# First-layer cross attention: softmax denominators from sums of two steps, with the output weights kept in memory meanwhile

## The chip, the cores and the metric

The kernel runs on one core of one Trainium2 chip. The metric is the device time of one execution in microseconds, the median of several runs; lower is better. Engines are named as in the profile: PE is TensorE (matmuls; PEld its weight loads), ACT is ScalarE, DVE is VectorE, POOL is GpSimd, SP is the queue that issues DMAs.

## The reference: what is computed

The program is a two-layer network (six sub-blocks, each followed by a layer norm). The change touches only the second sub-block, the first layer's cross attention, for 32 sequences of 56 tokens, 16 heads and 1500 keys each:

```python
q_r = jnp.einsum('bshq,hqr->bhsr', q_big, W_qr)
k_r = jnp.einsum('bld,hdr->bhlr', kv_r, W_kr)
scores = jnp.einsum('bhsr,bhlr->bhsl', q_r, k_r)
attn = jax.nn.softmax(scores, axis=-1)
ctx_c = jnp.einsum('bhsl,bld->bhsd', attn, kv_r)
ctx_lat = jnp.einsum('bhsd,hkd->bhsk', ctx_c, w_kc_kv)
...
return ctx @ Wo.T
```

The softmax denominator is the sum of the exponentials over the 1500 keys.

## The kernel before, in words

The stage first makes the queries of all tokens (`q_all`) and the product of the two output matrices (`w3`, 8 KB in each of 128 partitions), then goes through the 32 sequences b, and last multiplies the contexts by `w3` (`project`).

One sequence has 12 chunks of 125 keys, taken two at a time in STEPS = 6 steps, u = 0 to 5. For each chunk PE makes 125 x 896 scores in two halves of 448 columns (`key_scores`, two matmuls per half, L1811 and L1813), ACT takes their exponential into one of four buffers of `b_pt` (`exps`, L1199), and one step later PE multiplies them by the values (`values`, L1829). For the denominators POOL adds the two chunks of a step, 125 x 896, into `b_sum` (`pair_sum`, L1479, two instructions of 448 columns), and PE sums that over the 125 keys by four matmuls with a matrix of ones (L1838), which accumulate over the six steps in PSUM bank 7. There is one `b_sum`, so POOL's next sum waits until PE has read it.

Inside sequence b PE also prepares sequence b + 1. In step 0 it transposes the keys (`key_transposes`), which ACT copies (`keys_out`) and DVE splits (`keys_rest`, L797 and the cast L800). In steps 1 to 4 it computes 21 blocks of scores of 128 query rows (`row_scores`, L1797, k = 0 to 20) whose maxima DVE takes (`maxima`, L805); they share three PSUM banks, so block k waits until reduction k - 3 is done. The blocks are dealt out by hand: 3 at the end of step 1, then 4 between the key scores and 3 after `values` in steps 2 and 3, and the last 4 in step 4. `maxima_rows` (L1803) closes step 4. POOL in between turns the keys of sequence b + 2 in four parts (`turn_keys`, L1448 to L1456), once their DMA has landed.

In step 1 ACT moves the finished context of sequence b - 1 out of PSUM bank 6, and the denominators out of bank 7 (`context_out`); the first `values` of sequence b wait for bank 6. DVE then takes reciprocals (L813), SP spreads them by eight DMAs (L461), and DVE scales the context (`outputs`, L819).

All queues are written by hand in program order, with semaphores; nothing reorders them. The two places that matter here are PE's order within a step and DVE's order around `maxima`.

Of the kernel before, what the change touches and what calls it, by code (L numbers as in the profile page):

```python
# [12 lines left out]
F32 = mybir.dt.float32  # L13
# [5 lines left out]
NSEQ, S, D = 32, 56, 256  # L19
# [15 lines left out]
H = 16  # L35
# [56 lines left out]
def build(nc, a, out, stages=6):  # L92
# [300 lines left out]
    def _(sp):  # L393
# [83 lines left out]
        spread(NSEQ - 4)  # L477
        maxima_to_row(NSEQ - 1, 1)
        for b in range(NSEQ - 3, NSEQ):
            spread(b)  # L480
# [96 lines left out]
    def _(dve):  # L577
# [223 lines left out]

        def maxima(b, j):
            for k in range(ROWS):
                dve.wait_ge(b_rmm.sem, b_rmm.at((ROWS + 3) * b + 2 + k + 1))
                v.tensor_reduce(b_mx3[:, j, k // 3, k % 3:k % 3 + 1], ps[:, k % 3, 0:4 * KP], AX.X, ALU.max  # L805
                                ).then_inc(b_mxd.sem, 1)
            dve.wait_ge(b_mxd.sem, b_mxd.at(ROWS * (b + 1)))
            v.tensor_reduce(b_mx[:, j, :], b_mx3[:, j, :, :], AX.X, ALU.max).then_inc(b_mxc.sem, 1)

        def reciprocals(b):  # L810
# [10 lines left out]
        keys_rest(0, 0)  # L821
        maxima(0, 0)
        dve.wait_ge(xn_rdy.sem, xn_rdy.at(2 * NT))
        keys_rest(1, 1)
        maxima(1, 1)
        keys_rest(2, 0)
        maxima(2, 0)
        reciprocals(0)
        with dve.Fori(0, NSEQ // 2 - 2) as i:
            for j in range(2):  # L830
                b = 2 * i + j + 2
                keys_rest(b + 1, 1 - j)
                maxima(b + 1, 1 - j)
                outputs(b - 2)
                reciprocals(b - 1)
        keys_rest(NSEQ - 1, 1)
        maxima(NSEQ - 1, 1)
        outputs(NSEQ - 4)
        for b in range(NSEQ - 3, NSEQ):
            reciprocals(b)  # L840
            outputs(b)
        with dve.Fori(0, NT // 2) as i:
# [212 lines left out]
    def _(act):  # L1055
# [146 lines left out]
        def context_out(b):  # L1202

            act.wait_ge(b_pv.sem, b_pv.at(STEPS * (b + 1)))
            copy(q_ctx[:, :, bass.ds(S * b, S)], ps[:, 6, 0:CHUNK].rearrange("p (i s) -> p i s", s=S)
                 ).then_inc(b_oev.sem, 1)
            act.wait_ge(b_den.sem, b_den.at(STEPS * (b + 1)))
            if not (isinstance(b, int) and b == 0):
                act.wait_ge(b_rcp.sem, b_rcp.at(b))
            copy(b_ds[:], ps[:, 7, 0:QUART]).then_inc(b_dev.sem, 1)  # L1210

        def sequence(b, nb, nj):
            for u in range(STEPS):
# [188 lines left out]
    def _(pool):  # L1402
# [194 lines left out]
    def _(pe):  # L1597
# [220 lines left out]
        def values(b, u):  # L1818
# [13 lines left out]
            ins.then_inc(b_pv.sem, 1)  # L1832
            pe.wait_ge(b_two.sem, b_two.at(n + 1))
            if u == 0 and not (isinstance(b, int) and b == 0):
                pe.wait_ge(b_dev.sem, b_dev.at(b))
                take_waits()
            for q in range(4):
                ins = mm(ps[32 * q:32 * q + 32, 7, 0:QUART], b_ones[:], b_sum[:, QUART * q:QUART * q + QUART],  # L1838
                         start=u == 0, stop=u == STEPS - 1, skip_group_check=True)
            ins.then_inc(b_den.sem, 1)  # L1840

        def sequence(b, j, nb, first=False):

            for u in range(STEPS):
# [385 lines left out]
```

## Time and profile before

| | us |
|---|---|
| median of 3 runs (2684.38 to 2689.75) | 2688.05 |
| the profiled execution's own time | 2692.76 |
| its span in the profile | 2691.0 |
| the loop over the 32 sequences in the trace | 516 to 1496 |
| one sequence in the middle, L1811 at 976.50 to L1811 at 1007.14 | 30.64 |

Times in the trace count from the start of the span. A timeline row gives the start, the length from the first start to the last end of merged equal instructions, the engine and line, what is written from what, and how many; in brackets the idle time before it and what ended it. Matmuls overlap by a pipeline's depth, so the distance from one start to the next, and not the length, is what a group costs PE. An f32 matmul is recorded twice: x8 are four matmuls.

### The profile page before, as it was taken

The page shows a single profiled execution, that of the slowest core. Times are in us where ns is not written, and L with a number is a line of the kernel's source. Part 1 is how long each engine was busy: PE and PEld are TensorE (multiplying, and loading weights), DVE is VectorE, ACT ScalarE, POOL GpSimd, SP SyncE. Part 2 cuts the span into 40 slices and gives each one's busy share as a digit, 9 for nine tenths or more (in the row PEclk, how much of TensorE's full clock was granted, in tenths as well). Part 3 has the DMA queues.
Part 4 walks back from the last instruction along what each step waited for, and adds up shares of the span by engine and source line. Part 5 has one row for each costly group of instructions (what it writes and reads, how often), then busy time and mean ns, then how long its engine had stood idle before and what let it go on. Part 6 is the DMA issues. An engine that isn't in the chain of part 4 may idle for free. (4 is left out here: it accounts for less than half of the span.)

```text
span 2691.0 us, 48051 instructions
## 1 busy us (share of the span) xinstructions
PE 2433.3 (90%) x14905; PEld 1627.5 (60%) x14905; DVE 1631.8 (61%) x2699; ACT 1129.7 (42%) x2275; POOL 1387.5 (52%) x1230
## 2 busy tenths in 40 slices
PE   6458999699999999999999999888798799999997
PEld 2225666355555555555555654677666688888896
DVE  5867777555566655666555232566545676767565
ACT  4323222355555555555554121233333465545454
POOL 0222555466666666666665100255356465655564
PEclk7567999699999999999999999899779699999998
DMA  1000110000000000000000200000000155555464
GB/s 47 0 0 21 31 31 14 29 16 22 22 21 18 18 21 21 23 18 18 20 21 15 76 0 0 15 0 0 1 1 0 48 162 150 160 149 163 143 174 131
DMA packets 97873, 122.43 MB, mean 45 GB/s; under 512 B 18589, under 2 KB 75641, under 8 KB 97814
## 3 DMA queue, kind: packets, MB, share of 16 engines
q1 hardware_dynamic: 97814, 121.68, 15.8%
q8 instruction: 33, 0.54, 0.1%
q14 instruction: 26, 0.21, 0.0%
HBM read 112.11 MB, written 2.06 MB: 42 GB/s over the span
## 5 line engine op out<-in xcount | busy, mean ns | idle before, releaser
L1199 ACT ACTIVATE b_pt<-ps 125x448 f32<-125x448 f32 x768 | 393.6, 547 | 407.8 <-PE ps L1813 387.3
L1479 POOL TENSOR_TENSOR b_sum<-b_pt 125x448 f32<-125x448 f32 x384 | 431.7, 1144 | 217.1 <-PE ps L1838 197.5
L805 DVE TENSOR_REDUCE b_mx<-ps 128x1 f32<-128x500 f32 x672 | 401.9, 669 | 161.3 <-PE ps L1797 161.3
L1829 PE MATMUL ps<-b_pt,b_kvr 125*64 125x448 f32 x1536 | 331.0, 551 | 12.7 <-ACT q_ctx L1056 12.7
L1811 PE MATMUL ps<-q_all,b_khi 128*125 (+1 forms) x768 | 301.1, 392 | 3.3 <-DMA b_q<-b_mrow 2.4
L1813 PE MATMUL ps<-b_q,b_klo 128*125 128x448 f32 x768 | 281.4, 366 | 0.0
L1568 POOL TENSOR_TENSOR e_gulo<-e_wgu,e_guhi 128x512 fp32r<-128x512 f32 x136 | 190.3, 1399 | 143.3 <-ACT e_guhi L1056 141.4
L1797 PE MATMUL ps<-b_khi,b_q 96*128 96x500 f32 x672 | 255.1, 430 | 5.4 <-DVE b_khi L800 5.4
L797 DVE TENSOR_TENSOR b_klo<-ps,b_khi 64x375 fp32r<-64x375 f32 x128 | 69.9, 546 | 235.2 <-ACT b_khi L1056 233.2
L2088 PE MATMUL ps<-e_xlo,e_guhi 128*128 128x448 f32 x544 | 202.6, 372 | 0.0
L2088 PE MATMUL ps<-e_xhi,e_gulo 128*128 128x448 f32 x544 | 202.5, 372 | 0.0
L2088 PE MATMUL ps<-e_xhi,e_guhi 128*128 128x448 f32 x544 | 202.5, 372 | 0.0
L1829 PEld LDWEIGHTS ps<-b_pt,b_kvr 125*64 125x64 f32 x1536 | 95.8, 136 | 162.5 <-issue 120.9
L1536 POOL TENSOR_TENSOR n_km<-n_kf,n_hm 128x448 f32<-128x448 f32 x128 | 115.7, 936 | 142.7 <-ACT n_kf L1056 142.7
L1573 POOL TENSOR_TENSOR e_dlo<-e_wd,e_dhi 128x256 fp32r<-128x256 f32 x136 | 140.0, 1030 | 79.0 <-ACT e_dhi L1056 79.0
L1811 PEld LDWEIGHTS ps<-q_all,b_khi 128*125 128x125 f32 x768 | 143.6, 187 | 52.9 <-issue 23.7
L1029 DVE TENSOR_TENSOR e_hlo<-e_h,e_hhi 128x448 fp32r<-128x448 f32 x136 | 119.0, 875 | 87.9 <-ACT e_hhi L1056 87.9
L1797 PEld LDWEIGHTS ps<-b_khi,b_q 96*128 96x128 f32 x672 | 120.8, 191 | 84.2 <-issue 39.1
L773 DVE TENSOR_TENSOR a_prod<-ps,a_rope 96x448 f32<-96x448 f32 x256 | 141.7, 613 | 33.7 <-PE ps L1744 25.9
L1813 PEld LDWEIGHTS ps<-b_q,b_klo 128*125 128x125 f32 x768 | 144.5, 188 | 19.1
L1437 POOL TENSOR_TENSOR a_rot<-a_prod 96x448 f32<-96x448 f32 x64 | 73.5, 1149 | 141.9 <-PE ps L1753 97.2
L1056 ACT ACTIVATE e_hhi<-e_h 128x448 fp32r<-128x448 f32 x136 | 78.6, 578 | 134.3 <-DVE e_h L1027 134.3
(270 smaller groups left out, 4763.5 us busy)
## 6 DMA issues: line engine op xcount, KB each, us to landing
e_wgu<-in_W_exp SPq DMA_DIRECT2D x136, 256.0 KB, 2.9
e_tw<-route_rows SPq DMA_DIRECT2D x128, 224.0 KB, 3.3
e_wd<-in_W_exp SPq DMA_DIRECT2D x136, 128.0 KB, 2.5
b_kv<-in_ctx SPq DMA_DIRECT2D x32, 375.0 KB
b_rrep<-b_rec SPq DMA_DIRECT2D x256, 28.0 KB, 1.8
a_wq<-in_Wq SPq DMA_DIRECT2D x16, 128.0 KB, 2.1
a_wo<-in_Wo_T SPq DMA_DIRECT2D x16, 128.0 KB, 2.1
x_tok<-in_x SPq DMA_DIRECT2D x4, 448.0 KB, 6.4
```

Of the source, the lines that this page charges most:

```text
L773: ins = v.tensor_tensor(a_prod[:, q, k, :].rearrange("p (b s) -> p b s", s=S), ps[0:HALFQ, 2 * q + half, 0:CHUNK].rearrange("p (b s) -> p ...
L805: v.tensor_reduce(b_mx3[:, j, k // 3, k % 3:k % 3 + 1], ps[:, k % 3, 0:4 * KP], AX.X, ALU.max).then_inc(b_mxd.sem, 1)
L1029: v.tensor_tensor(e_hlo[:, j, :], e_h[:, j, :], e_hhi[:, j, :].bitcast(F32), ALU.subtract).then_inc(e_hl.sem, 1)
L1199: nc.scalar.activation(b_pt[:, c % 4, CHUNK * g:CHUNK * g + CHUNK], ps[0:KP, 3 + (2 * c + g) % 3, 0:CHUNK], ACT.Exp).then_inc(b_exp.sem, 1)
L1479: ins = p.tensor_tensor(b_sum[:, half], b_pt[:, 2 * u % 4, half], b_pt[:, 2 * u % 4 + 1, half], ALU.add)
L1568: p.tensor_tensor(e_gulo[:, j, :], e_wgu[:, j, :], e_guhi[:, j, :].bitcast(F32), ALU.subtract).then_inc(e_gul.sem, 1)
L1573: p.tensor_tensor(e_dlo[:, j, :], e_wd[:, j, :], e_dhi[:, j, :].bitcast(F32), ALU.subtract).then_inc(e_dl.sem, 1)
L1797: mm(ps[:, r, 0:4 * KP], b_q[0:MROW, nj, 128 * i:128 * i + 128], b_khi[0:MROW, nj, 4 * KP * r:4 * KP * r + 4 * KP], start=True, stop=True) ...
L1811: mm(bank, b_khi[:, j, KP * c:KP * c + KP], q_all[:, :, bass.ds(S * b, S)].rearrange("p (i g) s -> p g i s", g=2)[:, g, :, :], start=True, ...
L1813: mm(bank, b_klo[:, j, KP * c:KP * c + KP], b_q[:, j, CHUNK * g:CHUNK * g + CHUNK], start=False, stop=True).then_inc(b_st.sem, 1)
L1829: ins = mm(ps[64 * g:64 * g + 64, 6, 0:CHUNK], b_kvr[:, c, :], b_pt[:, c % 4, CHUNK * g:CHUNK * g + CHUNK], start=c == 0, stop=c == KC - 1 ...
L2088: ins = mm(ps[:, 2 * w + j, 0:CHUNK], m, x, start=n == 0, stop=n == len(parts) - 1)
```

## The change

The ones-matmuls run in every second step. POOL writes its sum of an even step into one of two new buffers `b_acc` and that of an odd step into `b_sum`; DVE adds `b_sum` to `b_acc` (`add_sums`, 125 x 896, three per sequence); PE multiplies `b_acc` by ones (`denominators`). So 3 groups of four ones-matmuls run per sequence and not 6: in steps 3 and 5, and, for the steps 4 and 5 of the sequence before, in step 1. The three adds stand on DVE: ahead of reduction k = 10 (pair p = 0), after the last maximum (p = 1), and after the next `keys_rest` (p = 2). ACT copies the denominators out in step 2 and no longer in step 1.

`b_acc` takes the place of `w3`, which is therefore stored to DRAM ahead of the loop (SP waits for ACT's last copy into it, POOL's first instruction of the loop waits for the store) and loaded again over the then unused `b_rope` and `b_tmp`, once the keys of the last sequence are turned.

```diff
+    b_acc = sb("b_acc", [KP, 2, NQ])
...
+    w3_again = sb("w3_again", [128, H // 2, D])
...
+        sp.wait_ge(a_prep_ev.sem, a_prep_ev.at(H))
+        sp.dma_start(w3_dram, w3[:]).then_inc(w3_st.sem, 16)
         sp.wait_ge(a_qb.sem, a_qb.at(H * NCH))
...
         maxima_to_row(NSEQ - 1, 1)
+        sp.wait_ge(b_kvt.sem, b_kvt.at(NSEQ))
+        sp.wait_ge(w3_st.sem, w3_st.at(16))
+        sp.dma_start(w3_again[:], w3_dram).then_inc(w3_ld.sem, 16)
...
+        def add_sums(b, p, j):
+
+            dve.wait_ge(b_two.sem, b_two.at(STEPS * b + 2 * p + 2))
+            acc = b_acc[:, (j + p) % 2, :]
+            v.tensor_tensor(acc, acc, b_sum[:], ALU.add).then_inc(b_add.sem, 1)
+
+        def maxima(b, j, first=False):
             for k in range(ROWS):
+                if k == 10 and not first:
+                    add_sums(b - 1, 0, 1 - j)
...
+            if not first:
+                add_sums(b - 1, 1, 1 - j)
...
                 keys_rest(b + 1, 1 - j)
+                add_sums(b - 1, 2, 1 - j)
                 maxima(b + 1, 1 - j)
...
+        def denominators_out(b):
+
+            act.wait_ge(b_den.sem, b_den.at(STEPS // 2 * (b + 1)))
...
                     context_out(b - 1)
+                if u == 2 and not (isinstance(b, int) and b == 0):
+                    denominators_out(b - 1)
                 exps(b, 2 * u + 1)
...
+            dst = b_sum[:] if u % 2 else b_acc[:, (j + u // 2) % 2, :]
...
-                if g == 0 and not (isinstance(n, int) and n == 0):
-                    pool.wait_ge(b_den.sem, b_den.at(n))
+                if g == 0 and u % 2 and not (isinstance(m, int) and m < 1):
+                    pool.wait_ge(b_add.sem, b_add.at(m))
+                if g == 0 and u % 2 == 0 and not (isinstance(m, int) and m < 2):
+                    pool.wait_ge(b_den.sem, b_den.at(m - 1))
...
+        pool.wait_ge(w3_st.sem, w3_st.at(16))
         p.memset(b_ones[:], 1.0).then_inc(b_one.sem, 1)
...
-            pe.wait_ge(b_two.sem, b_two.at(n + 1))
-            if u == 0 and not (isinstance(b, int) and b == 0):
+        def denominators(b, p, j):
+
+            pe.wait_ge(b_add.sem, b_add.at(STEPS // 2 * b + p + 1))
+            if p == 0 and not (isinstance(b, int) and b == 0):
...
             for q in range(4):
-                ins = mm(ps[32 * q:32 * q + 32, 7, 0:QUART], b_ones[:], b_sum[:, QUART * q:QUART * q + QUART],
-                         start=u == 0, stop=u == STEPS - 1, skip_group_check=True)
+                ins = mm(ps[32 * q:32 * q + 32, 7, 0:QUART], b_ones[:], b_acc[:, (j + p) % 2, QUART * q:QUART * q + QUART],
+                         start=p == 0, stop=p == STEPS // 2 - 1, skip_group_check=True)
...
+                if u in (3, 5):
+                    denominators(b, (u - 3) // 2, j)
+                elif u == 1 and not first:
+                    denominators(b - 1, 2, 1 - j)
...
+        pe.wait_ge(w3_ld.sem, w3_ld.at(16))
         pe.wait_ge(b_nrm.sem, b_nrm.at(NSEQ - 2))
```

How the order changes at two places. First DVE, in the loop, from the split of the next keys to the first reductions. Before:

```order
L793 REGISTER_ALU
L797 TENSOR_TENSOR b_klo<-ps,b_khi 64x3x125 x2
L800 CAST b_khi<-b_khi 64x6x125
L804 ISA
L805 TENSOR_REDUCE b_mx_125<-ps 128x1
```

Now, with the tenth reduction (k = 9) and what follows it behind the "..." (the rows of k = 1 to 8 are left out):

```order
L808 REGISTER_ALU
L812 TENSOR_TENSOR b_klo<-ps,b_khi 64x3x125 x2
L815 CAST b_khi<-b_khi 64x6x125
L819 REGISTER_ALU
L821 TENSOR_TENSOR b_acc<-b_acc,b_sum 125x896
L827 ISA
L828 TENSOR_REDUCE b_mx_125<-ps 128x1
...
L819 ISA
L821 TENSOR_TENSOR b_acc<-b_acc,b_sum 125x896
L827 REGISTER_ALU
L828 TENSOR_REDUCE b_mx_125<-ps 128x1
```

An add stands between the cast and the first reduction, and another between reductions 9 and 10. Second PE, at the end of step 4 of a sequence. Before:

```order
L1821 ISA
L1829 MATMUL ps<-b_pt,b_kvr 64x448 x4
L1833 REGISTER_ALU
L1838 MATMUL ps<-b_sum,b_ones 32x224 x4
L1803 MATMUL ps<-ident,b_mx 7x128
L1807 REGISTER_ALU
L1811 MATMUL ps<-q_all,b_khi 125x448
```

Now:

```order
L1866 ISA
L1874 MATMUL ps<-b_pt,b_kvr 64x448 x4
L1848 MATMUL ps<-ident,b_mx 7x128
L1852 REGISTER_ALU
L1856 MATMUL ps<-q_all,b_khi 125x448
```

The four ones-matmuls between `values` and the transpose of the maxima are gone, with their wait; so they are in steps 0 and 2.

## Rows read from the trace of the kernel before

**Rows 1.** Busy time by engine in the loop's steady part; PEclk is TensorE's clock

```profile
547.00:1467.00 920.00, 907.68 (x5160) 494.89 (x5160) 546.05 (x869) 473.50 (x990) 614.15 (x536) 1.00 0.07 20
```

**Rows 2.** Timeline of PE, one sequence

```profile
976.50 0.47 PE L1811 MATMUL ps<-q_all,b_khi 128*125 x1
...
980.62 0.58 PE L1838 MATMUL ps<-b_sum,b_ones 125*32 125x224 f32 x8
...
983.57 1.72 PE L1829 MATMUL ps<-b_pt,b_kvr 125*64 125x448 f32 x8 [0.41 <-ACT q_ctx L1056]
985.23 0.59 PE L1838 MATMUL ps<-b_sum,b_ones 125*32 125x224 f32 x8
...
990.99 0.59 PE L1838 MATMUL ps<-b_sum,b_ones 125*32 125x224 f32 x8
991.50 0.95 PE L1797 MATMUL ps<-b_khi,b_q 96*128 96x500 f32 x3
...
994.80 0.38 PE L1797 MATMUL ps<-b_khi,b_q 96*128 96x500 f32 x1
...
1002.54 0.59 PE L1838 MATMUL ps<-b_sum,b_ones 125*32 125x224 f32 x8
1003.05 0.28 PE L1803 MATMUL ps<-ident,b_mx 128*7 128x128 f32 x1
...
1007.14 0.47 PE L1811 MATMUL ps<-q_all,b_khi 128*125 x1
```

**Rows 3.** Timeline of ACT, steps 0 and 1 of that sequence

```profile
977.21 0.98 ACT L1199 ACTIVATE b_pt<-ps 125x448 f32<-125x448 f32 x2 [2.23 <-PE ps L1813]
...
982.76 0.55 ACT L1056 ACTIVATE q_ctx<-ps 128x448 f32 x1
```

**Rows 4.** Timeline of DVE, that sequence

```profile
983.06 1.24 DVE L800 CAST b_khi<-b_khi 64x750 fp32r<-64x750 f32 x1
...
992.04 4.19 DVE L805 TENSOR_REDUCE b_mx<-ps 128x1 f32<-128x500 f32 x7 [1.58 <-PE ps L1797]
...
1002.04 0.17 DVE L808 TENSOR_REDUCE b_mx<-b_mx 128x7 f32<-128x21 f32 x1
```

**Rows 5.** Timeline of POOL, that sequence; the last row is the next sequence's

```profile
981.65 2.24 POOL L1479 TENSOR_TENSOR b_sum<-b_pt 125x448 f32<-125x448 f32 x2
987.19 1.01 POOL L1448 TENSOR_TENSOR b_tmp<-b_kv,b_rope 125x384 f32<-125x384 f32 x1 [3.30 <-DMA b_kv<-in_ctx]
...
991.75 2.25 POOL L1479 TENSOR_TENSOR b_sum<-b_pt 125x448 f32<-125x448 f32 x2 [0.40 <-PE ps L1838]
993.97 1.83 POOL L1453 TENSOR_TENSOR b_kv<-b_kv,b_rope 125x768 f32<-125x768 f32 x1
...
1018.14 1.01 POOL L1448 TENSOR_TENSOR b_tmp<-b_kv,b_rope 125x384 f32<-125x384 f32 x1 [3.59 <-DMA b_kv<-in_ctx]
```

**Rows 6.** Groups by line, DVE: an add of 896 columns, all in SBUF

```profile
L656 DVE TENSOR_TENSOR m_t<-m_t,m_t 96x896 f32<-96x896 f32 x2 | 2.2, 1086 | 0.1
```

**Rows 7.** Timeline of DVE and POOL at 88 us; DVE's cast, shortest/median/longest ns

```profile
88.76 3.37 POOL L1426 TENSOR_TENSOR m_h<-m_h,m_cc 128x1120 f32<-128x1120 f32 x1 [77.30 <-DVE m_h L701]
89.65 3.42 DVE L716 TENSOR_TENSOR m_dub<-m_du,m_dub 32x896 fp32r<-32x896 f32 x1
...
L800 DVE CAST b_khi<-b_khi x32: 545/1214/1799, 497.6 to 1443.3; 64x750 fp32r<-64x750 f32 x32
```

**Rows 8.** Timeline at the end of the last sequence

```profile
1493.08 2.22 POOL L1479 TENSOR_TENSOR b_sum<-b_pt 125x448 f32<-125x448 f32 x2 [1.93 <-PE ps L1838]
...
1495.35 0.58 PE L1838 MATMUL ps<-b_sum,b_ones 125*32 125x224 f32 x8 [0.80 <-POOL b_sum L1479]
```

**Rows 9.** SP's and POOL's first instructions of the stage; a load with its us to landing

```profile
474.77 0.30 SPq L439 DMA_DIRECT2D b_rope<-in_c_ropek  x1
...
486.67 0.12 POOL L1496 MEMSET b_ones<- 125x32 f32 x1 [5.73 <-DVE q_all L747]
...
f_g<-in_gate_T SPq DMA_DIRECT2D x1, 704.0 KB, 4.3
```

More of the change, by code:

```diff
@@ L208, in build @@
     b_kvr = sb("b_kvr", [KP, KC, DC])
+    rope_base = cursor[0]
     b_rope = sb("b_rope", [KP, 2, KC, DC])
     b_tmp = sb("b_tmp", [KP, KC, DC])
+    sum_base = cursor[0]
     b_sum = sb("b_sum", [KP, NQ])
@@ L225, in build @@
     q_ctx = sb("q_ctx", [128, H // 2, T])
+    cursor[0] = phase_base + 4 * H * T
+    b_acc = sb("b_acc", [KP, 2, NQ])
+    assert cursor[0] <= after_q
+    cursor[0] = rope_base
+    w3_again = sb("w3_again", [128, H // 2, D])
+    assert cursor[0] <= sum_base
     cursor[0] = after_q
@@ L306, in build @@
     e_xlo = sb("e_xlo", [128, KD, T], F32R)
+    w3_dram = nc.dram_tensor("w3_kept", (128, H // 2, D), F32, kind="Internal").ap()
     rw_dram = nc.dram_tensor("route_rows", (NE, T), F32, kind="Internal").ap()
@@ L345, in build @@
     b_two, b_den, b_dev = sig("b_two"), sig("b_den"), sig("b_dev")
+    b_add, w3_st, w3_ld = sig("b_add"), sig("w3_st"), sig("w3_ld")
     b_dbl = sig("b_dbl")
@@ L800, in keys_rest @@
             v.tensor_copy(up, low.bitcast(F32)).then_inc(b_dbl.sem, 1)
-        def maxima(b, j):
+        def add_sums(b, p, j):
[3 more added lines that the diff above has]
+        def maxima(b, j, first=False):
             for k in range(ROWS):
+                if k == 10 and not first:
+                    add_sums(b - 1, 0, 1 - j)
                 dve.wait_ge(b_rmm.sem, b_rmm.at((ROWS + 3) * b + 2 + k + 1))
@@ L821, in _ @@
         keys_rest(0, 0)
-        maxima(0, 0)
+        maxima(0, 0, True)
         dve.wait_ge(xn_rdy.sem, xn_rdy.at(2 * NT))
@@ L826, in _ @@
         keys_rest(2, 0)
+        add_sums(0, 2, 0)
         maxima(2, 0)
@@ L836, in _ @@
         keys_rest(NSEQ - 1, 1)
+        add_sums(NSEQ - 3, 2, 1)
         maxima(NSEQ - 1, 1)
         outputs(NSEQ - 4)
-        for b in range(NSEQ - 3, NSEQ):
-            reciprocals(b)
-            outputs(b)
+        reciprocals(NSEQ - 3)
+        add_sums(NSEQ - 2, 2, 0)
+        outputs(NSEQ - 3)
+        reciprocals(NSEQ - 2)
+        add_sums(NSEQ - 1, 0, 1)
+        add_sums(NSEQ - 1, 1, 1)
+        outputs(NSEQ - 2)
+        add_sums(NSEQ - 1, 2, 1)
+        reciprocals(NSEQ - 1)
+        outputs(NSEQ - 1)
         with dve.Fori(0, NT // 2) as i:
@@ L1206, in context_out @@
                  ).then_inc(b_oev.sem, 1)
-            act.wait_ge(b_den.sem, b_den.at(STEPS * (b + 1)))
+        def denominators_out(b):
+            act.wait_ge(b_den.sem, b_den.at(STEPS // 2 * (b + 1)))
             if not (isinstance(b, int) and b == 0):
@@ L1240, in _ @@
         context_out(NSEQ - 1)
+        denominators_out(NSEQ - 1)
         norm(2)
@@ L1469, in keep_values, with pair_sum @@
             p.tensor_copy(b_kvr[:], b_kv[:, j, :, :]).then_inc(b_kvc.sem, 1)
-        def pair_sum(b, u):
-            n = STEPS * b + u
+        def pair_sum(b, u, j):
+            n, m = STEPS * b + u, STEPS // 2 * b + u // 2
+            dst = b_sum[:] if u % 2 else b_acc[:, (j + u // 2) % 2, :]
             for g in range(2):
@@ L1476, in pair_sum @@
                 pool.wait_ge(b_exp.sem, b_exp.at(4 * n + 3 + g))
-                if g == 0 and not (isinstance(n, int) and n == 0):
-                    pool.wait_ge(b_den.sem, b_den.at(n))
-                ins = p.tensor_tensor(b_sum[:, half], b_pt[:, 2 * u % 4, half], b_pt[:, 2 * u % 4 + 1, half], ALU.add)
+                if g == 0 and u % 2 and not (isinstance(m, int) and m < 1):
+                    pool.wait_ge(b_add.sem, b_add.at(m))
+                if g == 0 and u % 2 == 0 and not (isinstance(m, int) and m < 2):
+                    pool.wait_ge(b_den.sem, b_den.at(m - 1))
+                ins = p.tensor_tensor(dst[:, half], b_pt[:, 2 * u % 4, half], b_pt[:, 2 * u % 4 + 1, half], ALU.add)
             ins.then_inc(b_two.sem, 1)
@@ L1484, in sequence @@
             if not first:
-                pair_sum(b - 1, STEPS - 1)
+                pair_sum(b - 1, STEPS - 1, 1 - j)
             if ahead >= 1:
@@ L1489, in sequence @@
             for u in range(STEPS - 1):
-                pair_sum(b, u)
+                pair_sum(b, u, j)
                 if ahead == 2 and u < 4:
@@ L1510, in _ @@
         sequence(NSEQ - 1, 1, 0)
-        pair_sum(NSEQ - 1, STEPS - 1)
+        pair_sum(NSEQ - 1, STEPS - 1, 1)
         if stages < 3:
@@ L1870, in _ @@
         values(NSEQ - 1, STEPS - 1)
+        denominators(NSEQ - 1, STEPS // 2 - 1, 1)
         def project(t):
@@ L1874, in project @@
             for q in range(H // 2):
-                ins = mm(ps[0:TILE, TAIL[t % 2], 0:D], q_ctx[:, q, TILE * t:TILE * t + TILE], w3[:, q, :],
+                ins = mm(ps[0:TILE, TAIL[t % 2], 0:D], q_ctx[:, q, TILE * t:TILE * t + TILE], w3_again[:, q, :],
                          start=q == 0, stop=q == H // 2 - 1)
             ins.then_inc(tail_rdy.sem, 1)
+        pe.wait_ge(w3_ld.sem, w3_ld.at(16))
         pe.wait_ge(b_nrm.sem, b_nrm.at(NSEQ - 2))
```

## The prediction

> **What bounds the kernel now.** First the busy time by engine over the loop's steady part: PE works 907.68 of 920 us at the full clock (PEclk 1.00), no other engine over 614 [rows 1]. So PE bounds this stage, and only what shortens its queue or lets it wait less counts. Then the timeline of one sequence, 976.50 to 1007.14, 30.64 us [rows 2]: read the distances between starts. A group of ones-matmuls (L1838) costs PE 0.51 us (990.99 to 991.50, 1002.54 to 1003.05). PE has one wait of note: the first `values` (983.57) waits 0.41 us until ACT has emptied bank 6. The six groups are 3.1 us of a sequence; the change takes out three, 1.53 us, and 32 sequences of that would be 49 us. Last the timelines of ACT, DVE and POOL beside it [rows 3 to 5], for what each removed group is followed by.
>
> **The change, part by part.** I follow one sequence and carry d, by how much PE stands later (+) or earlier (-) than before at the same instruction. At 976.50 d = 0.
>
> *Step 0, the group at 980.62 goes.* Its 0.51 us leads to the wait for bank 6. ACT's chain from 977.21 to the end of the context's copy at 983.31 has no idle time in it (between the two rows shown stand four more, none with a bracket) [rows 3], and it begins with the first scores, which don't move. So `values` still start at 983.57; PE's wait grows from 0.41 to 0.92. The 0.51 is lost, d = 0. The copy of the denominators stood behind that copy in ACT's queue, not ahead, so moving it gives nothing here; in its new place ACT is busy half the time (473.50 of 920) [rows 1] and it waits for a PE group of a step earlier: nothing.
>
> *Step 1, the group stays but takes the sum from DVE.* `values` end where they did, PE is ready at 985.23. DVE's add stands behind the cast, which ends at 983.06 + 1.24 = 984.30 [rows 4]. An add of 896 f32 columns from and to SBUF takes 1.09 us [rows 6]. POOL is idle then: its sum ends at 983.89 and its next instruction starts at 987.19 [rows 5]. With 0.05 us from the end of a producer to PE, as at the tail (POOL's sum ends at 1495.30, PE starts at 1495.35) [rows 8], PE starts at 984.30 + 1.09 + 0.05 = 985.44: d = +0.21. Queued behind are the row scores and all of step 2.
>
> *Step 2, the group at 990.99 goes.* d = -0.30.
>
> *Step 3, the add ahead of reduction 10.* The seven reductions from 992.04 take 4.19 us, so one starts every 0.59 us (the last lasts 0.66) and k = 10, the fourth, starts at 993.81 [rows 4]. Row block 13 (PE, 994.80 [rows 2]) waits for reduction 10, since three banks go round: ready at 993.81 + 0.66 + 0.05 = 994.52, there were 0.28 us to spare. Now the add asks at 993.51 and takes 1.09, less the 0.07 by which neighbours overlap, so reduction 10 starts at 994.53 + W, and PE gets block 13 at 995.24 + W where it could have had it at 994.50. PE stalls 0.74 + W: d = +0.44 + W. W is what the add waits for POOL.
>
> *W.* A DVE instruction with two inputs in SBUF and a POOL instruction exclude each other in this trace: L716 starts at 89.65 while POOL's L1426 runs until 92.13, and ends at 93.07, after 3.42 us where the same width takes 1.09 [rows 6, 7]; POOL's own instruction took 3.37, having begun while DVE was in L714. In this very stage the cast takes 1.24 us where its shortest is 0.545 [rows 4, 7]: it ends 0.41 after POOL's sum (983.89), so the way is free 0.14 us before POOL's recorded end. Around the add POOL has, without the 0.40 us wait for PE that goes away, its sum of step 2 from 991.35 to 993.60 and right behind it a part of `turn_keys` of 1.83 us [rows 5]. The way is free from 993.46 to some 993.6, and the add asks at 993.51. POOL's times hang on the landing of the keys' DMA, which is 10.69 us after the sequence's start here and 11.00 in the next (987.19 - 976.50, 1018.14 - 1007.14) [rows 2, 5]; with 11.00 the add waits 0.26. I take W = 0.13 as the mean. Its bounds: 0, and, if the add comes 0.1 us too late and `turn_keys` is in, 993.57 + 1.83 - 0.14 - 993.51 = 1.75.
>
> The Trainium skill, page "SBUF — State Buffer", section "Who interferes with whom", states that the pair of ports that VectorE and GpSimd share is an exclusive lock held for the whole instruction, and that issue order decides who blocks. By that rule the add never runs at half speed but either at once or after POOL's whole instruction, which speaks against this change; an add priced by its own duration alone would have W = 0.
>
> *Step 4, the group at 1002.54 goes.* d = -0.07 + W. The transpose of the maxima (1003.05) then comes at 1002.98 + W; the last maximum is ready at 1002.21 + 0.44 + W + 0.05 = 1002.70 + W [rows 4]: no wait, 0.28 us left of 0.79. DVE's second add stands behind it, and behind that `outputs` and the reciprocal, 1 to 2 us later than now; SP's eight spread DMAs follow, ahead of the next keys' DMA in SP's queue. PE's group of step 5 needs the add more than 2 us later, POOL's next sum too.
>
> *Step 5* keeps its group; the add is long done. The next sequence starts with d = -0.07 + W = +0.06. The saving of 1.53 us is given back: 0.51 to ACT, 0.21 and 0.74 to DVE, 0.13 to POOL. POOL itself no longer waits for PE at every sum, but it was never on PE's path.
>
> *The ends.* Sequences 1 to 30: 30 x 0.06 = +1.8. Sequence 0 has no group of a sequence before: three groups go, 0.74 + 0.13 comes, -0.7. Sequence 31 has no row scores, so two groups go, -1.0, and at the tail POOL's sum no longer waits 1.93 us for PE [rows 8]: sum and add are done some 1.1 us after they now could start, before PE is through `values`, and the wait of 0.80 to 0.87 us ahead of the last group vanishes. Together -1.9.
>
> *The weights.* The store of 1 MB is issued behind ACT's last copy into `w3`, ahead of b_rope's load at 474.77, and POOL's first instruction starts at 486.67 [rows 9]: it has over 12 us. 704 KB land in 4.3 us [rows 9], so 1 MB in some 6.5. If it were issued only at 474.77 it would still be down at 481.3. The load has the last 70 us of the loop. Nothing; without that cover 6.5 us each.
>
> *Sum:* +1.8 - 0.7 - 1.9 = -0.8. In a few sequences (I take 2 or 3) the add will find `turn_keys` in, at 1.75 - 0.13 = 1.6 each: +4. Net +3 us on the profiled execution's own 2692.76, which lies 4.7 above the median of the runs shown. On that median: 2691.
>
> **The rivals.** *Faster: block 13 does not stall.* If DVE had the 0.74 us to spare, the sum would be 31 x 0.74 = 23 us less: 2668. It would take an add of under 0.35 us; the trace has 1.09 for the width [rows 6]. A smaller gain, if a removed group is worth its own 0.59 us [rows 2] and more, or W is 0 throughout: 2 x 31 x 0.08 + 4 + 4 = 13 us, 2678.
>
> *Slower: longer waits for POOL.* The spread DMAs now end closer to the next keys' DMA, and if that lands 0.3 to 0.5 us later, POOL's sum ends as much later and the add waits for it: W = 0.5, 31 x 0.37 = 11 us and more: 2702 to 2705. The point from which it decides: W above 0.3.
>
> *Much slower: the add comes behind `turn_keys` in most sequences.* It needs the add 0.1 us later or POOL as much earlier, which my hand-made times can't exclude: W = 1.75, 31 x 1.62 = 50 us: 2738. This is what the Trainium skill's rule ("SBUF — State Buffer", "Who interferes with whom") gives for the other issue order.
>
> *The groups cost nothing to remove.* If PE's time were set elsewhere throughout, also no change; against it speaks the 0.51 us from start to start.
>
> **How the numbers follow.** About 0.2% (5.4 us) is what a measurement of this kernel can tell from no change: 2683 to 2693. The forecast lies within it: 0.45. Longer waits for POOL 0.27, most adds behind `turn_keys` 0.10, a loss from elsewhere (the spread DMAs, the store) 0.03: slower 0.40. The two faster cases 0.15. The likeliest case's own range is 2683 to 2698; to hold 8 in 10 it goes from 2677 (the smaller gain) to 2716 (an add behind `turn_keys` in half of the sequences: 2691 + 15 x 1.6 = 2715).
>
> **What would show each step.** After: L1885 x96 groups of four and not 192; PE's wait ahead of the first `values` near 0.9 us per sequence; a wait of 0.2 ahead of the ones-matmuls in step 1; one of 0.7 to 1.0 ahead of row block 13, by DVE; the add's recorded time 1.09 in step 1 and 1.1 to 1.4 before reduction 10 (2.8 where `turn_keys` was first); a period of 30.6 to 30.8 us; no wait at the tail. The prediction is wrong if block 13 does not stall, if the period is under 30.4, or if the add before reduction 10 takes over 2 us on average.

## The result, and the profile after

| | before | after |
|---|---|---|
| median, us | 2688.05 (2684.38 to 2690.75) | 2708.86 (2707.7 to 2720.58) |
| ratio of the runs, 95% interval | | 1.0092 [1.0075, 1.0108] |
| span of the profiled execution, us | 2691.0 | 2706.8 |
| loop, transposes of sequence 1 to those of sequence 31, us | 920.25 | 946.75 |

Slower by 20.8 us between the medians, and clear of noise by the interval. The range held it; the forecast of 2691 was 18 us too low, and the likeliest case, no change (2683 to 2693), was not what happened. The loop has the whole loss: 26.5 us, of which the first sequence gives -0.7 and the others +27.2. Behind it the end gives back 2.4.

Busy time of the loop's steady part after, in the columns of [rows 1], and DVE's adds among the groups of the profile's page (busy time, mean ns of one, idle time before and what ended it):

```profile
547.00:1467.00 920.00, 857.06 (x4308) 468.82 (x4306) 654.35 (x929) 457.67 (x964) 612.04 (x524) 0.99 0.07 20
L821 DVE TENSOR_TENSOR b_acc<-b_acc,b_sum 125x896 f32<-125x896 f32 x96 | 143.9, 1499 | 11.1 <-POOL b_sum L1523 10.2
```

In 920 us PE is busy 50.6 us less than before. The ones-matmuls did go (96 groups for 192), but PE now waits, and its clock is no longer 1.00 throughout. The waits of PE and of its weight loads (PEld, which overlap PE's work) from 547 to 1462 us (waiting line, what it waited for: us in total, times, longest):

```profile
PEld ps L1842 <- DVE b_mx L828: 90.0, 143, 2.9
PE ps L1842 <- DVE b_mx L828: 34.5, 29, 2.6
PE ps L1874 <- ACT q_ctx L1091: 11.8, 29, 0.4
PE ps L1885 <- DVE b_acc L821: 2.6, 15, 0.2
```

The second row is row block 13, once a sequence: 29 stalls, 1.2 us on the mean. In the kernel before it had no stall. Now the timeline of PE in one of the good sequences, beside [rows 2] (L1811 is now L1856, L1829 L1874, L1838 L1885, L1797 L1842, L1803 L1848):

```profile
1046.69 1.72 PE L1874 MATMUL ps<-b_pt,b_kvr 125*64 125x448 f32 x8
...
1050.22 0.47 PE L1856 MATMUL ps<-q_all,b_khi 128*125 x1 [0.41 <-ACT b_pt L1234]
...
1051.30 1.72 PE L1874 MATMUL ps<-b_pt,b_kvr 125*64 125x448 f32 x8 [0.41 <-ACT q_ctx L1091]
1053.19 0.59 PE L1885 MATMUL ps<-b_acc,b_ones 125*32 125x224 f32 x8 [0.17 <-DVE b_acc L821]
...
1057.32 1.72 PE L1874 MATMUL ps<-b_pt,b_kvr 125*64 125x448 f32 x8
...
1063.05 0.49 PE L1842 MATMUL ps<-b_khi,b_q 96*128 96x500 f32 x1 [0.64 <-DVE b_mx L828]
1063.47 1.72 PE L1874 MATMUL ps<-b_pt,b_kvr 125*64 125x448 f32 x8
```

The waits for DVE are where the prediction put them: 0.17 in step 1, 0.64 at block 13. The wait for ACT in step 0 is there too, but in two places (0.41 ahead of a key score and 0.41 ahead of the first `values`). DVE and POOL around that block, in one that went badly (the first two rows) and in the one above (the last two):

```profile
717.40 2.79 DVE L821 TENSOR_TENSOR b_acc<-b_acc,b_sum 125x896 f32<-125x896 f32 x1
717.41 1.84 POOL L1494 TENSOR_TENSOR b_kv<-b_kv,b_rope 125x768 f32<-125x768 f32 x1
...
1061.28 1.13 DVE L821 TENSOR_TENSOR b_acc<-b_acc,b_sum 125x896 f32<-125x896 f32 x1
1061.42 2.66 POOL L1494 TENSOR_TENSOR b_kv<-b_kv,b_rope 125x768 f32<-125x768 f32 x1
```

It is one race with two outcomes. At 1061 the add took 1.13 us and `turn_keys` waited (2.66 for its usual 1.83); at 717 `turn_keys` ran at once and the add waited for all of it (2.79). The record of DVE starts 0.01 us ahead even there and is 1.7 us longer than the add takes alone (1.08): its recorded start is when it asks, not when it is let in. Counted over sequences 1 to 30: 21 adds took 1.08 to 1.32 us and 9 took 2.72 to 3.05. The add asks at 17.04 to 17.07 us of every sequence. In the 8 sequences where `turn_keys` part 2 asked by 17.09 the add lost; where POOL asked at 17.14 or later it won, but for one (17.35, and the add took 3.05). Sequence 30 has no `turn_keys` beside its add (1.08). POOL's time follows the landing of the keys' DMA: part 0 starts at 10.65 to 10.77 us in those 8 sequences and at 10.81 to 11.04 in the others.

What the 9 cost is not one size. PE behind two of these stalls, at 593 to 598 and 718 to 725 us, and the row by stretch of the 3.3 us behind each (the last number but two is the granted clock):

```profile
596.20 0.49 PE L1842 MATMUL ps<-b_khi,b_q 96*128 96x500 f32 x1 [2.31 <-DVE b_mx L828]
596.62 1.72 PE L1874 MATMUL ps<-b_pt,b_kvr 125*64 125x448 f32 x8
598.27 0.58 PE L1885 MATMUL ps<-b_acc,b_ones 125*32 125x224 f32 x8
```

```profile
720.84 0.56 PE L1842 MATMUL ps<-b_khi,b_q 96*128 96x500 f32 x1 [2.29 <-DVE b_mx L828]
721.33 3.25 PE L1874 MATMUL ps<-b_pt,b_kvr 125*64 125x448 f32 x8
724.52 0.59 PE L1885 MATMUL ps<-b_acc,b_ones 125*32 125x224 f32 x8
```

```profile
721.30:724.60 3.30, 3.30 (x13) 0.86 (x16) 1.24 (x3) 0.00 (x0) 2.95 (x3) 0.51 0.00 0
596.60:599.90 3.30, 3.30 (x22) 1.50 (x21) 1.88 (x4) 0.00 (x0) 3.03 (x3) 1.00 0.00 0
```

So the 27.2 us: the 21 sequences last 30.80 us on the mean against 30.68, 0.12 x 30 = 3.6; nine adds behind `turn_keys` at 1.62 each (32.42 less 30.80, from the three without a drop) 14.6; six drops of the clock at 1.53 (3.25 less 1.72) 9.2. Sum 27.4.

### The profile page after: what moved, and what is told of

The parts are those of the page before. It is cut to its first block and busy times, and to the rows that moved or that the text cites. A ratio compares the mean times of both kernels' runs of the same rounds, so it can differ in the third digit from the quotient of the medians.

```text
span 2706.8 us, 46622 instructions
## 1 busy us (share of the span) xinstructions
PE 2392.1 (88%) x14137; PEld 1605.0 (59%) x14137; DVE 1766.1 (65%) x2795; ACT 1126.2 (42%) x2275; POOL 1400.6 (52%) x1230
## 5 line engine op out<-in xcount | busy, mean ns | idle before, releaser
L1874 PE MATMUL ps<-b_pt,b_kvr 125*64 125x448 f32 x1536 | 336.2, 559 | 12.6 <-ACT q_ctx L1091 12.6
L1856 PE MATMUL ps<-q_all,b_khi 128*125 (+1 forms) x768 | 301.2, 392 | 16.1 <-ACT b_pt L1234 13.7
L1842 PE MATMUL ps<-b_khi,b_q 96*128 96x500 f32 x672 | 260.4, 438 | 41.1 <-DVE b_mx L828 35.7
L1523 POOL TENSOR_TENSOR b_acc<-b_pt 125x448 f32<-125x448 f32 x192 | 216.2, 1146 | 86.3 <-ACT b_pt L1234 86.3
L1523 POOL TENSOR_TENSOR b_sum<-b_pt 125x448 f32<-125x448 f32 x192 | 214.3, 1137 | 74.5 <-ACT b_pt L1234 62.2
L1842 PEld LDWEIGHTS ps<-b_khi,b_q 96*128 96x128 f32 x672 | 122.2, 193 | 143.3 <-DVE b_mx L828 100.8
L1874 PEld LDWEIGHTS ps<-b_pt,b_kvr 125*64 125x64 f32 x1536 | 96.4, 136 | 160.4 <-issue 128.9
L1856 PEld LDWEIGHTS ps<-q_all,b_khi 128*125 128x125 f32 x768 | 143.8, 187 | 80.0 <-ACT b_pt L1234 55.2
L821 DVE TENSOR_TENSOR b_acc<-b_acc,b_sum 125x896 f32<-125x896 f32 x96 | 143.9, 1499 | 11.1 <-POOL b_sum L1523 10.2
```

The costliest lines, as they stand in the source:

```text
L821: v.tensor_tensor(acc, acc, b_sum[:], ALU.add).then_inc(b_add.sem, 1)
L1523: ins = p.tensor_tensor(dst[:, half], b_pt[:, 2 * u % 4, half], b_pt[:, 2 * u % 4 + 1, half], ALU.add)
L1842: mm(ps[:, r, 0:4 * KP], b_q[0:MROW, nj, 128 * i:128 * i + 128], b_khi[0:MROW, nj, 4 * KP * r:4 * KP * r + 4 * KP], start=True, stop=True) ...
L1856: mm(bank, b_khi[:, j, KP * c:KP * c + KP], q_all[:, :, bass.ds(S * b, S)].rearrange("p (i g) s -> p g i s", g=2)[:, g, :, :], start=True, ...
L1874: ins = mm(ps[64 * g:64 * g + 64, 6, 0:CHUNK], b_kvr[:, c, :], b_pt[:, c % 4, CHUNK * g:CHUNK * g + CHUNK], start=c == 0, stop=c == KC - 1 ...
```

## The experiments

Each is timed in turns with the kernel before on the same chip. The changed kernel was timed apart from them: the kernel before took 2688.05 us beside it and 2687.17 to 2691.11 beside the experiments, so a difference between an experiment and the changed kernel is good to some 3 us. "Gap n" below is the distance from the start of `values` of step n to that of the next, the median over sequences 1 to 29. `values` of step n run in step n + 1, so gap 0 holds the ones-matmuls of step 1, gap 1 those of step 2 and row block 13, gap 2 those of step 3, gap 3 those of step 4, gap 4 those of step 5 and gap 5 those of step 0:

| gap after `values` | 0 | 1 | 2 | 3 | 4 | 5 | sum |
|---|---|---|---|---|---|---|---|
| before | 5.77 | 5.76 | 5.77 | 4.09 | 4.63 | 4.66 | 30.68 |
| after | 6.00 | 6.23 | 5.77 | 3.57 | 4.63 | 4.66 | 30.86 |
| e2 | 5.98 | 5.25 | 5.80 | 3.57 | 4.64 | 4.67 | 29.91 |
| e5 | 5.26 | 5.90 | 5.25 | 4.09 | 4.12 | 4.65 | 29.27 |
| e7 | 5.25 | 5.25 | 6.58 | 3.57 | 4.64 | 4.65 | 29.94 |
| e8 | 5.25 | 5.25 | 5.25 | 4.09 | 4.12 | 4.93 | 28.89 |
| e9 | 5.77 | 5.25 | 5.77 | 3.57 | 4.63 | 4.68 | 29.67 |

**e1, the order on POOL.** `turn_keys` parts 2 and 3 stand one sum later:

```diff
-                if ahead == 2 and u < 4:
-                    turn_keys(b + 2, j, u)
+                if ahead == 2 and u != 2:
+                    turn_keys(b + 2, j, u if u < 2 else u - 1)
```

> The changed kernel with parts 2 and 3 of turn_keys one step later on POOL, behind the sums of steps 3 and 4, so that nothing stands behind POOL's sum of step 2 when DVE asks for its add ahead of reduction 10. Theory (9 of 30 adds fell behind a 1.83 us part of turn_keys, at 1.6 us each, and 6 of those stalls were followed by 3.4 us of PE at the half clock, another 1.6 us each): no add over 1.4 us, no low clock in the loop, every period 30.7 to 30.9 us, the program 24 us faster than the changed kernel, 2683 to 2688, ratio to before 0.998 to 1.001. Rival (the loss is the store and load of the weights, or longer waits spread over all sequences): within 5 us of the changed kernel, 2704 to 2712. Rival (POOL's sum of step 3 takes the lock in the part's place): adds of 2.1 us, 2695.

2703.17 us, ratio 1.0069 [1.0056, 1.0082], not the 2683 to 2688 of the theory. No add came behind a part of `turn_keys` at block 13, and it still was slow. DVE and POOL in one sequence (it begins at 728.99):

```profile
740.83 1.01 POOL L1489 TENSOR_TENSOR b_tmp<-b_kv,b_rope 125x384 f32<-125x384 f32 x1 [4.45 <-DMA b_kv<-in_ctx]
...
744.96 2.25 POOL L1523 TENSOR_TENSOR b_acc<-b_pt 125x448 f32<-125x448 f32 x2
746.03 2.13 DVE L821 TENSOR_TENSOR b_acc<-b_acc,b_sum 125x896 f32<-125x896 f32 x1
...
757.04 2.68 POOL L1497 TENSOR_TENSOR b_kv<-b_kv,b_tmp 125x768 f32<-125x768 f32 x1
757.96 2.25 DVE L844 TENSOR_TENSOR q_ctx<-q_ctx,b_rrep 128x448 f32 x1
760.13 1.54 DVE L838 RECIPROCAL b_rec<-b_ds 128x224 f32<-128x224 f32 x1
```

The moved part 3 (757.04) now meets `outputs` (L844, 2.25 us and not 0.61), so the reciprocal starts at 31.1 us of the sequence and not 28.5. The spread DMAs, the next keys' DMA and `turn_keys` part 0 follow (part 0 at 11.8 us here, 10.9 after), POOL's sum of step 2 ends later, and the add waits for the sum. The add takes 1.65 us on the mean of sequences 1 to 30, so W is 0.57. That is the rival of longer waits (W = 0.5, 2702 to 2705 us), brought about by the cure, though the DMA comes later than it had. The clock fell once in this loop too, behind a stall of 1.61 us, while stalls of up to 1.65 us elsewhere left it alone. PE there, and the row of the 3.4 us:

```profile
999.50 0.49 PE L1842 MATMUL ps<-b_khi,b_q 96*128 96x500 f32 x1 [1.61 <-DVE b_mx L828]
999.92 2.26 PE L1874 MATMUL ps<-b_pt,b_kvr 125*64 125x448 f32 x8
...
1001.00:1004.40 3.40, 3.40 (x15) 1.36 (x12) 0.76 (x2) 0.00 (x0) 1.91 (x2) 0.50 0.00 0
```

**e2, the add three reductions later.**

```diff
-                if k == 10 and not first:
+                if k == 13 and not first:
```

> The changed kernel with the first add ahead of reduction 13 and not 10, nothing else. Row block 14 to 16, the next that need what stands behind it, come only after values and the ones-matmuls, over 2 us later. Theory (the time is lost by block 13 waiting for a reduction that stands behind the add): the wait at block 13 is gone in all sequences, about 0.1 us ahead of the ones-matmuls of step 3 comes, period 29.8 to 30.1, no low clock, program 2662 to 2670, ratio 0.990 to 0.993. Rival (the port, wherever the add stands): the add still meets the part of turn_keys, the ones-matmuls of step 3 now wait for it, period 30.5 and more, 2685 to 2705.

2658.49 us, ratio 0.9895 [0.988, 0.9909]: 50 us less than the changed kernel by one number, and 29 less than the kernel before (some 4 us better than the theory's 2662 to 2670). DVE and POOL in one sequence:

```profile
1007.69 1.83 POOL L1494 TENSOR_TENSOR b_kv<-b_kv,b_rope 125x768 f32<-125x768 f32 x1
...
1009.55 1.08 DVE L821 TENSOR_TENSOR b_acc<-b_acc,b_sum 125x896 f32<-125x896 f32 x1
1010.55 0.67 DVE L828 TENSOR_REDUCE b_mx<-ps 128x1 f32<-128x500 f32 x1
```

The add asks 0.03 us after part 2 is through here, and takes 1.08 us in all 30 sequences but one (1.11, where part 2 ends later). The margin is small: the add asks at 18.8 us of a sequence and part 2 ends at 18.2 to 19.0. Block 16, which waits for reduction 13, comes after a step's `values`, which cover the add. Gap 1 is 0.51 under before, the clock stays at full speed in the loop. The 30 periods lie within 29.85 to 29.95.

**e3, a short add.** The first add of a sequence covers 56 of its 896 columns; the rest of that sum is left out of the denominators.

```diff
+            cols = slice(0, 56) if p == 0 else slice(0, NQ)
+            acc = b_acc[:, (j + p) % 2, cols]
```

> The changed kernel with the first of the three adds (ahead of reduction 10) cut to 56 of 896 columns; the rest of that addition is left out, so part of the denominators is missing. What stays is the port's wait. Theory: in the sequences where the add comes first PE no longer waits at block 13 (0.8 us less, period 30.0), where it falls behind turn_keys the wait is 0.9 us shorter (1.5 us, period 31.6); how often it falls behind stays near 9 of 30; whether 1.5 us is enough for the clock to drop is open. Program 2670 to 2680. Rival (the stall has nothing to do with the add's length): 2705 to 2710.

2696.01 us, ratio 1.0036 [1.0023, 1.0049], between the theory's 2670 to 2680 and the rival's 2705 to 2710. PE's waits, 700 to 1400 us:

```profile
PE ps L1843 <- DVE b_mx L829: 28.3, 22, 1.4
PE ps L1857 <- ACT b_pt L1235: 9.8, 23, 0.5
```

An instruction of 0.21 us still costs 1.3 us at block 13 in all 29 sequences whose add has part 2 beside it, and not in 9 as I expected: it is recorded with 1.56 to 1.93 us, behind part 2, which comes earlier here (part 0 at 10.4 to 10.7 us of a sequence). In the first sequence and in sequence 30, where no part 2 is beside it, it takes 0.21 us, block 13 doesn't stall and the period is 29.8 us. So the add's length is what block 13 pays for where the race is won, and the rest of POOL's part where it is lost. No clock dropped behind these stalls of 1.07 to 1.44 us.

**e4, the weights alone.** The kernel before with the store and the reload of `w3`.

```diff
+        sp.dma_start(w3_dram, w3[:]).then_inc(w3_st.sem, 16)
...
+        sp.dma_start(w3_again[:], w3_dram).then_inc(w3_ld.sem, 16)
```

> The kernel before with only the store of the output weights ahead of the loop and their load near its end (over the unused rope tables). Theory: hidden, 2685 to 2691, ratio 0.999 to 1.001. Rival (POOL or PE waits for one of the two transfers): up to 7 us slower for each, 2695 to 2702.

2684.26 us, ratio 0.9996 [0.9983, 1.0009]: nothing, as forecast.

**e5, three of six groups alone.** The kernel before with every second group of ones-matmuls left out.

```diff
+            if u % 2 == 0:
+                return
             pe.wait_ge(b_two.sem, b_two.at(n + 1))
```

> The kernel before with the ones-matmuls in steps 1, 3 and 5 alone (three groups of four a sequence in place of six), each over the pair sum of its own step; the pair sums of steps 0, 2 and 4 are left out of the denominators, and VectorE adds nothing. It prices the removed groups by themselves. Theory of the prediction: a group of 0.51 us in steps 2 and 4 comes off the path, the one of step 0 doesn't (TensorE reaches the first values that much earlier and waits for ScalarE's chain of attention maxima and exponents), so a sequence takes 30.67 less 1.02, 29.65 us, the loop 920.3 - 30.6 = 889.7 us, the run 2657 us (2653 to 2661). Rival, every removed group counts: 29.14 us a sequence, 2641 us. Rival, the groups cost nothing: 2688 us.

2635.35 us, ratio 0.9802 [0.9789, 0.9816]. I had the wrong set in mind: with the sums of steps 1, 3 and 5 kept, the groups that go are those behind `values` 0, 2 and 4, and the one of step 0 stays. So this run tells nothing of step 0. It gives the price of the others: gaps 0, 2 and 4 fall by 0.51, 0.52 and 0.51, while gap 1 rises by 0.14, where PE now waits for POOL's sum.

**e9, the other three.** The return stands for odd u instead: the groups of steps 2, 4 and 0 go, as in the changed kernel, and no add comes.

```diff
+            if u % 2 == 1:
+                return
```

> The kernel before with the ones-matmuls of the pair sums 0, 2 and 4 alone, so that TensorE's groups in steps 1, 3 and 5 stay, where the changed kernel has its own, and those in steps 2, 4 and 0 go; the pair sums 1, 3 and 5 are left out of the denominators, and VectorE adds nothing. Theory of the prediction: the groups of steps 2 and 4 are worth 0.51 us each, that of step 0 nothing, since the time from the last values of a sequence to the first of the next (4.66 us) is ScalarE's chain: 29.65 us a sequence (30.68 less 1.02), the loop 31 us shorter, 2657 us (2653 to 2662). Rival, the group of step 0 counts too, as each of the three groups counted that are after the values 0, 2 and 4: 29.15 us a sequence, 2641 us.

2654.32 us, ratio 0.986 [0.9835, 0.9884]. Gaps 1 and 3 fall by 0.51 and 0.52, gap 5, where a group is gone as well, stays at 4.68: the period is 29.65 us and the loop 889.51. PE's waits, 700 to 1400 us; the kernel before has only the second:

```profile
PE ps L1814 <- ACT b_pt L1199: 10.2, 23, 0.5
PE ps L1832 <- ACT q_ctx L1056: 9.3, 23, 0.4
```

The group of step 0 was hidden behind ACT's chain. Its 0.5 us has become a wait for ACT.

**e6, the add asks later.** Two small multiplications stand ahead of it:

```diff
                 if k == 10 and not first:
+                    for scratch in (ln_sq, ln_var):
+                        v.tensor_tensor(scratch[:], ln_d[:], ln_d[:], ALU.mult)
                     add_sums(b - 1, 0, 1 - j)
```

> The changed kernel with two small additional multiplications of VectorE (112x16 into two scratch tiles that nothing reads there) right ahead of the first add of a sequence, so that it asks for its operands 0.2 to 0.35 us later than at 17.05 us of the sequence. Theory (the race with GpSimd's part 2 of the turned keys, issued at about 17.1 to 17.3 us, decides the time): nearly all 30 first adds fall behind it and take 2.7 to 3.1 us, TensorE stands 2.3 to 2.6 us at row block 13 in each sequence, the granted clock drops behind many of these stalls, and a sequence takes 32.4 where it doesn't and 34.0 us where it does: 21 more of them by 1.6 to 3.3 us, 2743 to 2778 us. Rival, only the length of VectorE's row of work counts and not who asks first: 0.35 us a sequence, 2719 us.

2778.78 us, ratio 1.0345 [1.0324, 1.0366], at the upper end of the theory's 2743 to 2778: 70 us for 0.3 us of work a sequence. DVE, POOL and PE in one sequence, and two stretches of it:

```profile
998.21 1.90 DVE L827 TENSOR_TENSOR ln_sq<-ln_d 112x16 f32<-112x16 f32 x1
998.26 1.81 POOL L1496 TENSOR_TENSOR b_kv<-b_kv,b_rope 125x768 f32<-125x768 f32 x1
...
1000.03 0.16 DVE L827 TENSOR_TENSOR ln_var<-ln_d 112x16 f32<-112x16 f32 x1
1000.12 1.08 DVE L821 TENSOR_TENSOR b_acc<-b_acc,b_sum 125x896 f32<-125x896 f32 x1
...
1001.84 0.78 PE L1844 MATMUL ps<-b_khi,b_q 96*128 96x500 f32 x1 [2.49 <-DVE b_mx L830]
1002.55 2.96 PE L1876 MATMUL ps<-b_pt,b_kvr 125*64 125x448 f32 x8
```

```profile
998.21:1002.55 4.34, 1.85 (x7) 0.97 (x5) 4.34 (x7) 1.53 (x3) 3.14 (x4) 0.90 0.00 0
1002.55:1005.97 3.42, 3.42 (x18) 0.93 (x17) 0.99 (x2) 0.00 (x0) 2.70 (x2) 0.63 0.00 0
```

One of the three DVE instructions is caught behind part 2 in each of the 29 sequences that have a part 2 there (sequence 30 has none, and lasts 30.85 us). 7 periods are 32.4 to 32.7, 16 are 33.9 to 34.6, and 6 are 35.5 to 35.7, where the low clock lasted 6.8 and not 3.4 us. The price of one lost race, up to 5 us, is thus seen where nearly every sequence loses it.

**e7, the group of step 1 into step 0.** Add at k = 13, third add ahead of `keys_rest`, third group where PE waits for ACT anyway:

```diff
+        add_sums(b - 1, 2, 1 - j)
         keys_rest(b + 1, 1 - j)
...
-                elif u == 1 and not first:
+                elif u == 0 and not first:
```

> The changed kernel with the first add ahead of reduction 13 and with the denominators of the third pair of the sequence before in step 0, where TensorE waits for ScalarE anyway, instead of step 1; the third add stands ahead of the keys' remainders for that, so that it is done in time. Theory: from the 29.89 us of the sequence with the first add ahead of reduction 13, the group leaves step 1 (-0.51) and the wait for the third add behind the copy goes (-0.21), while step 0 takes the group at no cost up to the 0.92 us that TensorE waits there: 29.2 us a sequence, 21 us less than that kernel in the loop, 2638 us (2632 to 2650). Rival, the group in step 0 is not hidden, or TensorE waits there for the third add (up to 0.55 us): 29.7 us, 2653 us.

2659.11 us, ratio 0.9889 [0.9874, 0.9905], as e2 and outside the theory's 2632 to 2650. The sequence got shorter in gap 0 by 0.73 us, as expected, and longer in gap 2 by 0.78:

```profile
1009.25 1.83 POOL L1494 TENSOR_TENSOR b_kv<-b_kv,b_rope 125x768 f32<-125x768 f32 x1
...
1010.25 1.78 DVE L821 TENSOR_TENSOR b_acc<-b_acc,b_sum 125x896 f32<-125x896 f32 x1
...
1012.18 0.58 PE L1885 MATMUL ps<-b_acc,b_ones 125*32 125x224 f32 x8 [0.67 <-DVE b_acc L821]
```

PE and DVE come to step 3 earlier, POOL doesn't (the keys' DMA sets it), and the add is caught behind part 2 again; the group of step 3 waits 0.67 for it. The period, 29.94 us, is near the 29.7 of the rival, but the wait is in another step than it said.

**e8, all moved.** Add at k = 14, its group in step 4, the two others in step 0:

```diff
+                if u == 4:
+                    denominators(b, 0, j)
+                elif u == 0 and not first:
+                    denominators(b - 1, 1, 1 - j)
                     denominators(b - 1, 2, 1 - j)
```

> The changed kernel with the first add ahead of reduction 14, its group of denominators in step 4, and those of the other two pairs one behind the other in step 0 of the next sequence; the third add ahead of the keys' remainders. Only one group of 0.51 us is left outside step 0. Theory: TensorE's wait ahead of the first values (0.92 us with the kernel after) takes up two groups of 0.51 us but for 0.10 us, nothing waits for VectorE, and a sequence takes 28.7 us: (28.7 - 30.67) x 30 = -59 us on the kernel before, 2628 us (2620 to 2645). Rival, another engine's chain (ScalarE's exponents, GpSimd's turned keys) has become the bound by then: no less than the 2638 us of the kernel with one group in step 0.

2631.25 us, ratio 0.9787 [0.9772, 0.9802], the best: 58 us under before on its chip, 78 under the changed kernel. PE's step 0, and ACT within it:

```profile
1007.29 1.72 PE L1874 MATMUL ps<-b_pt,b_kvr 125*64 125x448 f32 x8
1008.95 0.96 PE L1885 MATMUL ps<-b_acc,b_ones 125*32 125x224 f32 x16
...
1012.22 1.72 PE L1874 MATMUL ps<-b_pt,b_kvr 125*64 125x448 f32 x8 [0.41 <-ACT q_ctx L1091]
...
1010.55 0.98 ACT L1234 ACTIVATE b_pt<-ps 125x448 f32<-125x448 f32 x2 [0.34 <-PE ps L1858]
```

Gap 5 holds two groups in 4.93 us where before held one in 4.66; the others are as short as they get with one group left outside step 0. From 700 to 1400 us PE shows no wait for DVE. The 0.41 for ACT stays: behind two groups PE's key scores come later, ACT waits 0.34 for them, and its chain ends 0.27 later.

## Why the prediction was right or wrong

*Step 0, the group is lost to ACT.* Right in what it cost: gap 5 is 4.66 us before and after, and e9 shows it without any add. The detail was off: the wait ahead of the first `values` did not grow to 0.92 but stayed 0.41, and 0.4 to 0.5 came up ahead of a key score, which waits for ACT to empty a score bank.

*Step 1, +0.21.* Right: gap 0 is 0.23 longer, DVE's add takes 1.09 behind the cast, PE waits 0.17.

*Steps 2 and 4, -0.51 each.* Right, by gap 3 (-0.52), and by e2 and e9 for gap 1.

*Step 3, block 13 stalls 0.74 + W.* Right in place and, for the add that wins the race, nearly in size: over the sequences without a lost race gap 1 is 0.43 longer against a forecast of +0.74 - 0.51 + 0.13 = 0.36. W was 0 to 0.24 us in the 21 sequences (1.08 to 1.32 recorded), 0.09 on the mean, forecast 0.13. Lost, the race made W 1.64 to 1.97, against a forecast bound of 1.75. e2 confirms the cause: with that stall gone gap 1 is 0.98 shorter than after and the period 29.9.

*The number of adds behind `turn_keys`.* This term of the sum was mis-sized, and is the first half of the error: "I take 2 or 3", and there were 9. The two requests lie within 0.35 us of each other, my DMA landing times were 10.69 and 11.00, and 8 of the 9 losing sequences have 10.65 to 10.77. The first of my two is on the losing side. The trace of before held the scatter: part 0 starts at 10.68 to 11.00 us of its sequences (10.45 in one), and in 12 of 29 by 10.77. That 10.77 divides the two outcomes only the trace after shows, but the count warns of far more than 2 or 3. I read the scatter off two sequences and priced the others as accidents.

*The price of each.* The second half: 1.6 assumed, 1.62 measured in three, but 3.1 in the six where the clock fell. The prediction had no term for TensorE's clock, as the loop of before has 1.00 throughout [rows 1]. It had no stall over 0.41 us in it either.

Together: 9 x 1.62 less the 4 allowed is 10.6 us, the clock 9.2, and 1.8 from 0.12 in place of 0.06 a sequence, 21.6 us. The loop and its ends came to +24 (27.2 less 0.7 and 2.4) where the sum had +3. The medians differ by 20.8 and the two spans by 15.8: the stages outside the loop took 8 us less in the profiled execution after, where the granted clock over the 1130 us from 1560 on was 0.94 and not 0.92. The forecast of the first sequence (-0.7) came out, the ends gave 2.4 for 1.9, the tail's wait for POOL has gone ([rows 8] had 0.80; the last two groups, at 1515.75 and 1517.92, have none), and the weights cost nothing (e4).

*The rivals.* "Most adds behind `turn_keys`" and "longer waits for POOL" are both real: the first was a third of the sequences here and all of them in e6, the second came in e1. I kept them apart as cases for the whole loop, each with a mean W. The truth was a mixture within one execution, which the width of the range covered but the likeliest value did not. That it did is in part luck: the range's upper end allowed 15 lost races at 1.6 us, 9 came, and the clock's 9.2 us, for which there was no term, filled most of the rest. The sign of a period of 30.6 to 30.8 us held for the 21 sequences (30.80) and not for the 9 (32.4 and 33.9); a wait near 0.9 ahead of the first `values` was not seen. That an exclusive lock goes to who asks first is what the Trainium skill says ("SBUF — State Buffer", "Who interferes with whom"), and 28 of the 29 adds with a part 2 beside them agree with it, if some 0.05 us are allowed between the two engines' records: the add won where its recorded start was 0.07 us or more ahead of POOL's, and lost where it was at most 0.02 ahead (717.40 against 717.41). One (sequence 19, asked 0.29 us ahead of POOL and still lost) does not agree, and is left open.

Left open too is why three of the nine stalls of 2.3 us left the clock alone, and one of 1.6 us in e1 did not.

## What to carry to other kernels

Ahead of adding a VectorE instruction with both inputs in SBUF, lay its request beside every GpSimd instruction of its neighbourhood, over all iterations and not one: where the two lie within the scatter of a DMA's landing, price the lost race in full, and move the instruction to where GpSimd is idle and TensorE has work that covers it (e2: 50 us for one number). Lay them side by side again after each further change: what shortens the bounding engine's path moves one side of the race and not the other (e7). A group that is taken off the bounding engine counts only where the engine doesn't wait next for a chain that did not move; put what has to stay there into such a wait (e8). And a stall of TensorE of 2.3 us may cost another 1.5 us behind it, by the clock (6 of 9 here).

## What the runs showed of the hardware

- The granted clock fell to 0.5 behind PE idle times of 2.2 to 2.6 us in 6 of 9 cases after, for 3.4 us each, and behind 2.2 to 3.1 us in 22 of 29 sequences of e6, six times for 6.8 us. It fell once behind 1.61 us (e1), and never behind the 29 stalls of e3, 1.44 us at most.
- A VectorE instruction of 0.16 us that is caught behind a GpSimd instruction takes 1.90 (e6): nearly all of it is the wait for GpSimd's 1.81, whatever the waiter's own length.
- The recorded start of a VectorE instruction can lie ahead of GpSimd's and the instruction still run second (717.40 and 717.41; 998.21 and 998.26).
